# A last band without sorting: every expert on every row, weighted by VectorE, and two moves on GpSimd's queue

## What was changed

For the last band (LAST = 6) nothing is sorted. VectorE spreads the two weights of each row over eight columns (`all_gates`), TensorE keeps the four turned column groups of the band (two of them now in conv), and after the beat loop, which ends with beat 511, it runs 32 units, one for each group of four columns and each expert. A unit has two first products of 128x448 (`dense_first`), two Gelus of that size on ScalarE, and eight second products of 112x128 (`dense_second`), which VectorE adds to t_row, each times its column of weights (`dense_add`, four instructions). The second bias is a product of the turned weights with a block matrix of b2 (`bias_product`), once a group. Ranks, places, scatter, visits, stores of rows and gathers of band 6 are gone. The gathers of band 5 stay at their beats on GpSimd; its mixes move between VectorE's units 4 to 31, and its store moves behind the last of them, between the second and the third strip of band 6.

For all bands, SCATTER becomes (10, 35), 25 beats in place of 28, and GpSimd's `rstd2` of beats 53 and 57 stands ahead of that beat's two gathers and no longer behind them. The core of the diff:

```diff
+    LAST = NC - 1
+    UNIT = [(g, e) for g in range(4) for e in range(E)]
+    BIAS_AT = 4
     BEATS = 16 * QUADS
     START = 40
     VISITS = (0, 1, 2, 4, 6, 8, 10, 12, 14)
     PAIRS = (NT + 1) // 2
-    SCATTER = (10, 38)
+    SCATTER = (10, 35)
...
+        def tnT_at(n, g):
+
+            return conv[g - 2] if n == LAST and g >= 2 else tnT[g % 2]
+
+        def dense_h_bank(u, f):
+            return (kg_bank[f], (e_bank, back)[f])[u % 2]
...
+            def store_strip(n, s):
+                for a in range(2):
+                    sp.dma_start(out[:, 8 * n + 2 * s + a, :, :].rearrange("b w c -> w b c"),
+                                 cols(t_row[n % 3], 4 * s, 4)[a * W:(a + 1) * W]).then_inc(out_stored[n % 3], 16)
+
             def store_out(n):
                 sp.wait_ge(mixed, 2 * COLS * (n + 1))
-                for a in range(2):
-                    for s in range(STRIPS):
-                        sp.dma_start(out[:, 8 * n + 2 * s + a, :, :].rearrange("b w c -> w b c"),
-                                     cols(t_row[n % 3], 4 * s, 4)[a * W:(a + 1) * W]).then_inc(out_stored[n % 3], 16)
+                for s in range(STRIPS):
+                    store_strip(n, s)
...
+                if n == NC and o == 0:
+                    sp.wait_ge(blocks_zero, 1)
+                    for k in range(4):
+                        sp.dma_start(b2_blocks[E * k:E * k + E, k * C:(k + 1) * C], b2).then_inc(blocks_loaded, 16)
+            for g in range(4):
+                if g == 2:
+                    store_out(LAST - 1)
+                sp.wait_ge(dense_added, E * (g + 1))
+                sp.wait_ge(bias_added, g + 1)
+                store_strip(LAST, g)
...
+                if n == NC and o == 0:
+                    pool.wait_ge(main_done, STEPS * NC)
+                    pool.memset(b2_blocks[:, :], 0.0).then_inc(blocks_zero, 1)
...
-                if 0 <= n - 2 < NC:
+                if n < NC and o in (53, 57):
+                    rstd2(2 * n + (o - 53) // 4)
+                if 0 <= n - 2 < LAST:
                     for i in rows_moved(o, GATHER):
                         gather(n - 2, i)
                 if n < NC:
@@ -611,10 +661,6 @@
                         rstd1(2 * n + 4)
                     if o == 48 and 2 * n + 5 < UNITS:
                         rstd1(2 * n + 5)
-                    if o == 53:
-                        rstd2(2 * n)
-                    if o == 57:
-                        rstd2(2 * n + 1)
...
+            act.wait_ge(main_done, STEPS * NC)
+            for u, (g, e) in enumerate(UNIT):
+                act.wait_ge(dense_h, u + 1)
+                if u >= 2:
+                    act.wait_ge(dense_y, u - 1)
+                for f in range(2):
+                    ins = act.activation(dense_hT[u % 2][:, f * 4 * T:(f + 1) * 4 * T], dense_h_bank(u, f)[:, 0:4 * T],
+                                         ACT.Gelu, bias=expert_cols(e, 2 * HID + f, 1))
+                ins.then_inc(dense_gelu, 1)
...
+            def all_gates(n):
+
+                s0 = SOFT * n
+                dve.wait_ge(soft_step, s0 + 16)
+                for k, tile in enumerate((dl, sc)):
+                    nc.vector.tensor_tensor(by_col(tile), by_col(oh[k]),
+                                            wt[n % 2][:, k * COLS:(k + 1) * COLS].unsqueeze(2).to_broadcast([T, COLS, E]),
+                                            ALU.mult).then_inc(soft_step, 1)
+                dve.wait_ge(soft_step, s0 + 18)
+                nc.vector.tensor_tensor(ex2[:, :], dl[:, :], sc[:, :], ALU.add).then_inc(dense_gates, 1)
+
+            def take_gates_T():
+                dve.wait_ge(gates_turned, 1)
+                dve.tensor_copy(gates_T[:, :], misc[0:4 * E, 0:4 * T]).then_inc(gates_T_ready, 1)
+
+            def dense_add(u):
+
+                g, e = UNIT[u]
+                if u == 0:
+                    dve.wait_ge(dense_gates, 1)
+                dve.wait_ge(dense_y, u + 1)
+                if e:
+                    dve.wait_ge(dense_added, u)
+                if e == BIAS_AT + 1:
+                    dve.wait_ge(bias_added, g + 1)
+                for k in range(4):
+                    c = 4 * g + k
+                    to = t_row[LAST % 3][:, c * C:(c + 1) * C]
+                    ins = dve.scalar_tensor_tensor(out=to, in0=hy_bank[u % 3][0:T, k * C:(k + 1) * C],
+                                                   scalar=ex2[:, c * E + e:c * E + e + 1], in1=to,
+                                                   op0=ALU.mult, op1=ALU.add)
+                ins.then_inc(dense_added, 1)
+
+            def add_bias(g):
+                dve.wait_ge(dense_bias, g + 1)
+                dve.wait_ge(dense_added, E * g + BIAS_AT + 1)
+                to = t_row[LAST % 3][:, 4 * g * C:4 * (g + 1) * C]
+                nc.vector.tensor_tensor(to, to, misc[0:T, 0:4 * C], ALU.add).then_inc(bias_added, 1)
...
-                        ranks(n - 1)
+                        if n - 1 < LAST:
+                            ranks(n - 1)
+                        else:
+                            all_gates(n - 1)
...
-                if 0 <= m - 2 < NC:
+                if 0 <= m - 2 < LAST - 1:
                     for i in rows_moved(at, GATHER):
                         mix(m - 2, i)
+            for u in range(len(UNIT)):
+                dense_add(u)
+                if u == 0:
+                    take_gates_T()
+                if UNIT[u][1] == BIAS_AT:
+                    add_bias(UNIT[u][0])
+                if u >= 4:
+                    for i in range(part(u - 4, len(UNIT) - 4, 2 * COLS), part(u - 3, len(UNIT) - 4, 2 * COLS)):
+                        mix(LAST - 1, i)
...
+            def turn_gates():
+                pe.wait_ge(dense_gates, 1)
+                misc_free()
+                for g in range(4):
+                    mm = pe.transpose(misc[0:4 * E, g * T:(g + 1) * T], ex2[:, 4 * g * E:4 * (g + 1) * E], row_ident)
+                mm.then_inc(gates_turned, 1)
+
+            def dense_first(u):
+                g, e = UNIT[u]
+                if u >= 2:
+                    pe.wait_ge(dense_gelu, u - 1)
+                for f in range(2):
+                    mm = pe.matmul(dense_h_bank(u, f)[:, 0:4 * T], expert_cols(e, f * 128, 128), tnT_at(LAST, g)[:, :],
+                                   start=True, stop=True, skip_group_check=True)
+                mm.then_inc(dense_h, 1)
+
+            def dense_second(u):
+                e = UNIT[u][1]
+                pe.wait_ge(dense_gelu, u + 1)
+                if u >= 3:
+                    pe.wait_ge(dense_added, u - 2)
+                for k in range(4):
+                    for f in range(2):
+                        at = f * 4 * T + k * T
+                        mm = pe.matmul(hy_bank[u % 3][0:T, k * C:(k + 1) * C], dense_hT[u % 2][:, at:at + T],
+                                       expert_cols(e, HID + f * C, C), start=(f == 0), stop=(f == 1),
+                                       skip_group_check=True)
+                mm.then_inc(dense_y, 1)
+
+            def bias_product(g):
+                if g == 0:
+                    pe.wait_ge(blocks_loaded, 16 * 4)
+                    pe.wait_ge(gates_T_ready, 1)
+                else:
+                    pe.wait_ge(bias_added, g)
+                pe.matmul(misc[0:T, 0:4 * C], gates_T[:, g * T:(g + 1) * T], b2_blocks[:, :],
+                          start=True, stop=True, skip_group_check=True).then_inc(dense_bias, 1)
+
+            pe.wait_ge(tnT_ready, 4 * NC)
+            pe.wait_ge(kb_act, 8 * QUADS * NC)
+            pe.wait_ge(conv_ready, STEPS * NC)
+            pe.wait_ge(t_added, 2 * QUADS * NC)
+            pe.wait_ge(y_out, NT * LAST)
+            for u in range(len(UNIT)):
+                dense_first(u)
+                if u:
+                    dense_second(u - 1)
+                if u == 1:
+                    turn_gates()
+                if UNIT[u][1] == BIAS_AT:
+                    bias_product(UNIT[u][0])
+            dense_second(len(UNIT) - 1)
```

More of the change, by code:

```diff
@@ L63, in visit @@
         n, o = divmod(beat - BEATS - START, BEATS)
-        if not 0 <= n < NC or beat % 16 not in VISITS:
+        if not 0 <= n < LAST or beat % 16 not in VISITS:
             return None
@@ L70, in pair_turned @@
         if i == SLOTS - 1:
-            return (n + 1, 0) if n + 1 < NC else None
+            return (n + 1, 0) if n + 1 < LAST else None
         return (n, i // 2 + 1) if i % 2 == 0 and i // 2 + 1 < PAIRS else None
@@ L145, in metaformer_kernel @@
         rT = [sb(f"rT{i}", [KR, COLS * T], F32R) for i in range(2)]
-        kb = sb("kb", [WIN, GSLOTS * POS * PATCHES])
+        kb_all = sb("kb", [128, GSLOTS * POS * PATCHES])
+        kb = kb_all[0:WIN, :]
         win = [sb(f"win{i}", [WIN, HALF]) for i in range(WSLOTS)]
@@ L151, in metaformer_kernel @@
         tnT = [xnT, r_lin]
+        dense_hT = [kb_all[:, i * 8 * T:(i + 1) * 8 * T] for i in range(2)]
```

(43 more changed lines are left out.)

## The computation

```python
x = x + involution(ln(x))           # 7x7 kernels made from each position, 16 groups
t = x.reshape(4, 3136, 128)
xf = ln(t).reshape(-1, 128)
probs = softmax(xf @ gate_w + gate_b)          # 8 experts
top2_vals, top2_idx = top_k(probs, 2)
cw = zeros(N, 8); cw[row, top2_idx] += top2_vals
for e in range(8):
    h = gelu(xf @ W1[e] + b1[e])               # 128 -> 256
    acc = acc + cw[:, e] * (h @ W2[e] + b2[e]) # 256 -> 128
out = t + acc
```

## The kernel as it stood

| | |
|---|---|
| median of three runs | 1160.74 us (1157.42 to 1160.8) |
| the profiled execution | 1164.43 us, span 1162.5 us |
| busy: PE, PEld | 894.5 us (77%), 800.5 us (69%) |
| busy: DVE, ACT, POOL | 496.3 us (43%), 555.4 us (48%), 497.2 us (43%) |
| mean granted TensorE clock | 0.847 |

### Profiler output for the unedited kernel

One profiled execution on the slowest core, in us unless ns is written; L12 is line 12 of the kernel. 1 busy time (PEld: TensorE's weight loads), 2 busy tenths in 40 slices (PEclk: granted clock), 3 DMA queues, 4 the chain that ended last, 5 costly groups with the idle time before them and its releaser, 6 DMA issues. The chain is left out here.

```text
span 1162.5 us, 29674 instructions
## 1 busy us (share of the span) xinstructions
PE 894.5 (77%) x11249; PEld 800.5 (69%) x11249; DVE 496.3 (43%) x1612; ACT 555.4 (48%) x1198; POOL 497.2 (43%) x536
## 2 busy tenths in 40 slices
PE   2578779889998969989799878989899885625820
PEld 1467667778887858878688767879789875524710
DVE  6112134235454645536464354533554264505422
ACT  4443444365764557555565555544655334312410
POOL 3000012621066651656347470555617462657145
PEclk9987766679999989988899898997799786957865
DMA  6647862626374564836556384644646222323312
GB/s 149 143 94 162 270 147 44 177 64 155 85 176 128 118 155 115 213 92 162 133 116 179 94 198 103 163 110 105 142 103 157 76 72 81 89 69 91 103 53 67
DMA packets 184077, 144.02 MB, mean 124 GB/s; under 512 B 65110, under 2 KB 169558, under 8 KB 183488
## 3 DMA queue, kind: packets, MB, share of 16 engines
q1 hardware_dynamic: 168114, 115.03, 40.1%
q0 software_dynamic: 14336, 25.72, 8.6%
q10 hardware_dynamic: 1486, 1.38, 0.5%
HBM read 89.70 MB, written 52.36 MB: 122 GB/s over the span
## 5 line engine op out<-in xcount | busy, mean ns | idle before, releaser
L569 POOL DMA_INDIRECT xrows<-tn,pos x224 | 222.2, 992 | 296.8 <-DVE pos L963 142.2
L1156 PE MATMUL kg<-rT,wk 98*112 98x112 f32 x1792 | 273.0, 316 | 34.0 <-ACT kb L670 28.1
L670 ACT ACTIVATE kb<-kg 112x896 f32<-112x896 f32 x224 | 205.6, 918 | 188.9 <-PE kg L1156 187.5
L589 POOL DMA_INDIRECT got<-yrows,pos x224 | 214.3, 957 | 172.1 <-issue 74.2
L1156 PEld LDWEIGHTS kg<-rT,wk 98*112 98x112 f32 x1792 | 237.4, 210 | 59.6 <-ACT kb L670 41.3
L720 ACT ACTIVATE hT<-hy,staged 128x128 f32<-128x128 f32 x490 | 153.1, 366 | 188.6 <-PE hy L1260 181.9
L1190 PE MATMUL e<-kb,win 112*32 112x64 f32 x6272 | 199.2, 290 | 13.8 <-ACT kb L670 7.1
L984 DVE COPY staged<-table 128x642 f32 x245 | 124.7, 509 | 189.3 <-DVE yo L993 175.6
L1190 PEld LDWEIGHTS e<-kb,win 112*32 112x32 f32 x6272 | 169.0, 129 | 34.5 <-issue 17.1
L1260 PE MATMUL hy<-xT,staged 128*128 128x128 f32 x980 | 177.1, 309 | 14.9 <-DVE yo L993 13.8
L1270 PE MATMUL hy<-staged,hT 128*128 128x128 f32 x980 | 166.2, 296 | 6.6 <-ACT xT L712 2.4
(11 more groups left out here) (113 smaller groups left out, 604.0 us busy)
## 6 DMA issues: line engine op xcount, KB each, us to landing
win<-xpad SPq DMA_DIRECT2D x56, 784.0 KB
xin<-xrows SPq DMA_DIRECT2D x56, 256.0 KB
yrows<-yo SPq DMA_DIRECT2D x56, 256.0 KB
t_row<-in_x_dram SPq DMA_DIRECT2D x64, 112.0 KB
xpad<-xs SPq DMA_DIRECT2D x240, 28.0 KB
out_dram<-t_row SPq DMA_DIRECT2D x56, 112.0 KB
xs<-in_x_dram SPq DMA_DIRECT2D x48, 112.0 KB
xrows<-tn SPq DMA_DIRECT2D x4, 896.0 KB, 15.1
```

Source lines behind the costliest of these rows:

```text
L569: pool.indirect_dma_start(xrows[n % 2], bass.IndirectOffsetOnAxis(ap=pos[n % 2][:, i:i + 1], axis=0), tn[:, c * C:(c + 1) * C], None) \
L589: pool.indirect_dma_start(got[:, slot * C:(slot + 1) * C], None, yrows[n % 2], bass.IndirectOffsetOnAxis(ap=pos[n % 2][:, k * COLS + c:k * ...
L670: act.activation(kb[:, lo:lo + 8 * PATCHES].rearrange("p (h k) -> p h k", h=2), kg[0:WIN, :].rearrange("p (h k) -> p h k", h=2)[:, :, 0:4 ...
L1156: mm = pe.matmul(kg_bank[j % 2][0:WIN, i * PATCHES:(i + 1) * PATCHES], wk[:, at:at + WIN], r[:, :, :, b4 + i], start=True, stop=True, skip ...
```

## On the chip

Change in run time: -4.6%.

The changed kernel took 1109.89 us (median of ten runs) against 1160.96 before, with a ratio of 0.9538 and a 95% interval of 0.9492 to 0.9583. The forecast was 1100, from 1078 to 1132, and 1088 to 1114 for its own case. So the sign holds, and the size to within 10 us, but the sum of the middle does not hold term by term. The profiled execution took 1110.62 us, its span 1108.6, so 53.9 us less than the span before.

What follows compares the result with a forecast made beforehand. It took GpSimd's gathers to bound the end and TensorE the middle, with stalls at beats 38 and 62. 1164.4 less 29 (tail) and 32 (middle) gave 1103.4; with 3.7 off for the median, 1100 us, range 1078 to 1132.

Steps and rivals of the forecast that it cites:

- its own case: Whole kernel: the forecast's terms hold, median 1100 us, within 1088 to 1114; chance 0.55.
- the sum of the middle: Bands before the tail: 20 us from waits plus 19 from the clock less 7 for the roots, 32; bounds 5 and 50.
- Dense stage: Last band: 32 units of 3.38 us on TensorE, with bias products and turning 112 us at full clock, other engines hidden.
- Tail: From band 5's last put_y to the end, 122.7 us for 145.3, and that put_y 6.5 earlier: gain 29 (26 to 31).
- The rivals with a swinging or a low clock: Dense stage: clock swings at 0.83, 135 us, total 1123, chance 0.08; or stays low, 224 us, total 1212, chance 0.03.
- Scatter and clock: Beat 38, six bands: scatter in 25 beats saves 20 us of the 25.7 us xin wait; recovered clock gives 19 more.
- No clock at 0.5 after beat 38: Sign for after the xin wait: the clock need not fall, a product takes 0.225 us, not 0.45.
- The rival in which the whole clock comes back: Middle: half-clock stretches go with the short stalls, roots and gathers follow; 50 us gained there, 1082; chance 0.12.
- only the tail gains: Middle: time saved at beat 38 returns at beat 62, since gathers set the logits; 1127 us; chance 0.22.
- The roots ahead of the gathers: Beats 53 and 57: two gathers go after each root; loss 7 us, bounds 1 gained to 2.5 lost a band.
- the step from a profiled execution to the median: Whole kernel: the three other runs' median, 1160.74 us, lay 3.7 below the profiled 1164.43, so 3.7 was taken off.

Runs made afterwards that it cites:

- e3: Changed kernel with the scatter over beats 10 to 37 again and the roots behind the gathers again, so the dense last band alone: 1131.35 us, ratio 0.9684.
- e1: Changed kernel with the second normalisation's roots behind the gathers of beats 53 and 57 again: 1094.88 us, ratio 0.9418.

## Looking back

### Why the prediction held in its sum, and which step failed

**Dense stage.** Forecast 112 us, measured 989.46 to 1099.3, 110: a unit took 3.27 where I had 3.38. The Gelu took 0.63 (the nearest row had 0.72) and was hidden, VectorE's addition 0.344 (0.35), and VectorE waited 62.6 us for TensorE there, so no other engine held a unit. The rivals with a swinging or a low clock fall: 1.00 in the whole window. The Trainium skill, in "TensorE: Matmul & The Clock Gate", section "A second HAM failure mode: psum-queue depth-cycling", puts such a swing down to short idle times between groups of matmuls. This trace shows none in the dense stage (TensorE busy 100.00 of 100 us), though the units go through banks, and no swing, so it does not go against that.

**Tail.** 29 forecast, 34.3 measured in the profiled executions (the times of e3 allow 29 to 37). The end after the last mix was 8.4 forecast, 7.9 measured. From the turn of beat 62 to the last put_y it was 50.8 us before and is 42.5 now (989.31): 8.3, not 6.5, near the upper bound of 8.5. From put_y to the end 119.3 for 122.7, mostly the units.

**Scatter and clock.** The xin wait returned 21.8 us, forecast 20. With the clock I had 39; e1's middle shows 35.6 for this part (966.36 to 930.78), e3 against e1 36.5 by the medians and 30.9 by the ratios. The clock's share is smaller than my 19: TensorE's busy time fell by 13.2 in e1 and 10.6 in the changed kernel. The sign "No clock at 0.5 after beat 38" did not come true: in the ten microseconds from 506 the mean was 0.66. The rival in which the whole clock comes back (1082) falls, and so does "only the tail gains" (1127): it takes e3, with the scatter undone, to come out there (1131). But that rival named what happened, at too large a size: the two later gathers cost about 16 of the 35.6 us that the scatter had saved, not all of them.

**The roots ahead of the gathers: this step failed.** "I take a loss of 1 a band in the middle and 2 in the last two, 7 in all." It cost 16.05 us in the profiled execution, 15.0 by the medians and 13.9 by the ratios, above even my bound of 2.5 in each of five. I had the place right (gather 26, the mixes, the logits) and that the roots would start no earlier after their input (551.12, 0.08 after ve). I priced it as a swap of one root with two gathers. The traces show no swap: GpSimd idles some 2 us in front of nine of the ten roots, because the root's input isn't there when its turn comes (18.0 us), and from gather 8 to gather 26 it takes 19.9 us more in five bands. The row that said so was in my own list: at 947.92 GpSimd already waited 0.97 us for VectorE, with the gathers still ahead of the root. I also counted part of the lateness as hidden in the DMA queue, while VectorE waited 17.8 us more for gathered rows (49.6 against 31.8 in e1), and I followed it only to the logits, not to yo.

The sum of the middle, by the profiled executions: 35.6 - 16.05 = 19.5 us, where I had 39 - 7 = 32. The tail's 5 too few took back part of that. This was luck: with the tail as forecast, the median would have been near 1115 and outside the 1088 to 1114 of the forecast's own case, though inside the whole range. I also took 3.7 us off for the step from a profiled execution to the median, where it was 0.7.

### What to carry to other kernels

On an engine that takes its queue in order, an instruction moved forward past others must have its input by then: look at how long before its start the input was ready. A root that starts 0.1 us after its input has nothing to gain from going earlier; all that it passes has to wait with it, once for each such root, and if part of what it passes feeds its own input, as here through the mixes, the input comes later too. And where a late step stands in the order of an engine that also frees PSUM tiles, follow it to every tile behind it, not only to the one whose wait is largest; moving the logits two beats was worth 15 to 22 us in three kernels, at least as much as the placing of the roots.

### What was not expected of the hardware

The mean granted clock of a stretch does not tell what the clock cost there. Up to the turn of beat 62 it was 0.88 before and 0.86 after the change, and yet the same 10,708 instructions were busy for 10.6 us less, as the windows above show: the mean counts idle time as well. And a wait of about the same length was followed differently: in the changed kernel TensorE stood 2.50 us until 506.34, and the clock was 0.66 in the ten microseconds from 506 and 1.00 in the next ten; in e1 it stood 2.15 us until 504.40, and the clock was 0.99 in the ten from 504, with TensorE busy 8.38 of them, and 0.66 in the next ten. So in these two stretches the length of the wait alone does not tell when the clock fell.
